# Five token blocks instead of four ahead of the expert loop, and six expert sums last on VectorE

**Profiler page.** How to read it: one execution, slowest core, us unless ns; L and a number is a source line. 1 busy time by engine, 2 the same in 40 slices (tenths; PEclk the granted TensorE clock), 3 DMA queues, 4 the chain that set the end, 5 groups by cost and what they waited for, 6 DMA issues and landing times.

```text
span 437.7 us, 8181 instructions
## 1 busy us (share of the span) xinstructions
PE 359.6 (82%) x2278; PEld 323.6 (74%) x2279; DVE 278.5 (64%) x666; ACT 219.5 (50%) x470; POOL 184.4 (42%) x172
## 2 busy tenths in 40 slices
PE   2795595999999409999999999999999799796605
PEld 2585474878787308999999999999988688675404
DVE  5988999696969303444444444544458797985294
ACT  2386455565757204555555555555465656644201
POOL 4133545778778750000000000000037788877892
PEclk9886578999999857999999999999999989999858
DMA  8996000811111111222222222222101211112133
GB/s 233 348 337 254 0 0 20 246 42 49 42 48 42 48 52 50 62 65 64 63 60 60 60 61 65 66 60 60 38 26 48 52 44 41 45 43 55 48 96 96
DMA packets 44322, 34.92 MB, mean 80 GB/s; under 512 B 5985, under 2 KB 39569, under 8 KB 44305
## 3 DMA queue, kind: packets, MB, share of 16 engines
q1 hardware_dynamic: 40208, 26.31, 19.8%
q0 software_dynamic: 4096, 8.40, 6.6%
HBM read 19.09 MB, written 15.60 MB: 79 GB/s over the span
## 4 chain that ended last, share of the span: by engine, by line
PE 37%; POOL 34%; issue 12%; DVE 12%; DMA 3%; ACT 1%; SPq 1%; POOLq 0%; DVEq 0%
POOL slots L510 16%; PE pair L811 11%; POOL up_hi L520 9%; POOL up_lo L520 7%; PE pair L794 6%; PE pair L802 5%; PE pair L795 5%; PE pair L796 5%; PE turned L776 3%; DVE xn L1134 2%; POOL up_lo L490 2%; DVE up_lo L1316 1%; DVE up_hi L1311 1%; DMA rec_room<-in_L_attn_w_gate_dram 1%; PE bytok L691 1%
## 5 line engine op out<-in xcount | busy, mean ns | idle before, releaser
L520 POOL DMA_INDIRECT up_hi<-moved,slot_i x32 | 38.6, 1205 | 171.5 <-DMA moved<-state 162.1
L510 POOL DMA_INDIRECT slots<-xn,slot_i x64 | 72.4, 1131 | 29.3 <-issue 29.3
L1421 DVE TENSOR_TENSOR act_e<-rec_room,pair 128x352 f32<-128x352 f32 x71 | 37.0, 522 | 50.0 <-ACT rec_room L1050 50.0
L811 PE MATMUL pair<-wd_sb,rec_room 128*128 x426 | 59.0, 275 | 0.7 <-ACT rec_room L1054 0.7
L811 PEld LDWEIGHTS pair<-wd_sb,rec_room 128*128 128x128 f32 x426 | 56.2, 191 | 0.9 <-issue 0.9
L956 ACT ACTIVATE act_room<-pair 128x512 f32<-128x512 f32 (+1 forms) x48 | 28.7, 598 | 50.5 <-PE pair L549 33.8
L1054 ACT ACTIVATE rec_room<-pair 128x384 f32<-128x384 f32 x71 | 34.9, 492 | 36.8 <-PE pair L802 36.8
L794 PE MATMUL pair<-up_hi,part_hi 128*128 x142 | 52.8, 372 | 0.0
L1050 ACT ACTIVATE rec_room<-pair 128x352 f32<-128x352 f32 x71 | 33.0, 465 | 36.1 <-PE pair L796 36.1
L1414 DVE TENSOR_TENSOR part_lo<-turned,part_hi 128x128 fp32r<-128x128 f32 x71 | 20.7, 292 | 46.4 <-ACT part_hi L1044 46.4
L795 PE MATMUL pair<-up_lo,part_hi 128*128 x142 | 46.3, 326 | 0.0
(11 more groups left out here) (166 smaller groups left out, 825.7 us busy)
## 6 DMA issues: line engine op xcount, KB each, us to landing
room<-slots SPq DMA_DIRECT2D x71, 64.0 KB, 1.8
moved<-state SPq DMA_DIRECT2D x71, 64.0 KB, 1.5
slots<-act_e SPq DMA_DIRECT2D x11, 384.0 KB, 6.6
room<-in_L_attn_x_dram SPq DMA_DIRECT2D x4, 512.0 KB, 4.5
out_dram<-up_hi SPq DMA_DIRECT2D x8, 256.0 KB, 2.3
results<-in_L_ffn_Wg_dram SPq DMA_DIRECT2D x1, 1408.0 KB, 6.9
results<-in_L_ffn_Wu_dram SPq DMA_DIRECT2D x1, 1408.0 KB, 10.7
wd_sb<-in_L_ffn_Wd_dram SPq DMA_DIRECT2D x2, 512.0 KB, 11.7
```

The source lines that it names most:

```text
L510: pool.indirect_dma_start(slots, bass.IndirectOffsetOnAxis(ap=slot_i[:, c, t : t + 1], axis=0), xn[:, t, :], None).then_inc(scattered, 16)
L520: pool.indirect_dma_start(got[c][:, t, :], None, moved, bass.IndirectOffsetOnAxis(ap=slot_i[:, c, t : t + 1], axis=0)).then_inc(gathered[f ...
L811: last = pe.matmul(pair[2][:, 1, 0:P], actT[:, j % 2, c * P : (c + 1) * P], wd_flat[:, bass.ds(e * (EC * P) + c * P, P)], start=(c == 0), ...
L1421: dve.tensor_tensor(act_e[:, j % 2, 0:I], silu_e[:, j % 2, :], pair[j % 2][:, 1, 0:I], ALU.mult).then_inc(e_act_done, 1)
```

**Old kernel.**

- median of the timed runs: 440.43 us
- span of the profiled execution: 437.7 us
- busy: TensorE / VectorE / ScalarE / GpSimd: 359.6 / 278.5 / 219.5 / 184.4 us
- scatters (L510, 64), mean of one: 72.4 us, 1131 ns
- gathers (L520, 32 into `up_hi`, 32 into `up_lo`), mean of one: 38.6 us, 1205 ns and 32.7 us, 1021 ns
- sums (L1311), slices of 128x128, shortest / median / longest: 336 / 344 / 1415 ns
- mean granted TensorE clock, 153 to 175 us / 175 to 322 us: 0.62 / 1.00
- projections on TensorE start, ahead of the loop: 81.73, 103.78, 125.82 us
- projections on TensorE start, behind the loop: 317.76, 340.91, 365.96, 390.09 us

**Task.**

```python
def _L0_attn_ref(x, ...):                      # x is the normalised input
    h = _rmsnorm(x, ln1_w)
    x_in = h @ w_in.T
    gate = jax.nn.sigmoid(h @ w_gate.T)
    a = jax.nn.sigmoid(a_param + x_in @ w_a.T)
    y = gate * _hawk_scan(x_in, a)             # new = a*state + sqrt(1 - a*a + 1e-8) * x_in
    x = x + y @ w_out.T
    h2 = _rmsnorm(x, ln2_w)
    mlp = jax.nn.silu(h2 @ w_mlp_gate.T) * (h2 @ w_mlp_up.T) @ w_mlp_down.T
    return x + mlp

def _L0_ffn_ref(hidden_states, ...):           # T = 4096 tokens, E = 8 experts, K = 2
    logits = x @ gate_w
    top_v, top_i = jax.lax.top_k(logits, K)
    top_p = jax.nn.softmax(top_v, axis=-1)
    ...
    g = jnp.einsum('th,ehi->tei', x, Wg)
    u = jnp.einsum('th,ehi->tei', x, Wu)
    d = jnp.einsum('tei,eih->teh', jax.nn.silu(g) * u, Wd)
    expert_out = jnp.einsum('te,teh->th', combine, d)
    shared = jax.nn.silu(x @ Sg) * (x @ Su) @ Sd
    return (expert_out + shared).reshape(b, s, h)

xn = _layernorm(x, axis=-1)
s = _L0_attn_ref(xn, ...)
g = _silu(_L0_ffn_ref(xn, ...))
x = x + s * g
```

**Patch.** The number of blocks ahead of the expert loop becomes 5, on all engines. Behind the loop three blocks are left. VectorE sums the expert results of block 0 within block 5, of block 1 within block 6, and of blocks 2 to 7 after the last MLP product of block 7. ScalarE takes the silus of blocks 2 to 7 after its part of block 7. GpSimd's program and the DMA queue's are the same.

```diff
-    HALF = NB // 2
+    FRONT = 5
...
-            with pe.Fori(1, HALF) as b:
+            with pe.Fori(1, FRONT) as b:
                 run_block(b)
...
-            pe.wait_ge(hT_lo_done, HALF + 2)
+            pe.wait_ge(hT_lo_done, FRONT + 2)
...
-            project(HALF)
+            project(FRONT)
             e_down(0, TILES - 1)
 
             pe.wait_ge(e_out_done, TILES + 3)
-            run_block(HALF, projected=1)
-            for b in range(HALF + 1, NB - 2):
+            run_block(FRONT, projected=1)
+            for b in range(FRONT + 1, NB - 2):
                 run_block(b)
             run_block(NB - 2, ahead=1)
             run_block(NB - 1, ahead=0)
...
                 if not ahead:
                     take_shared(b)
-                    silu_final(NB - 3)
-                    silu_final(NB - 2)
...
-            run_block(HALF)
+            run_block(FRONT)
             silu_final(0)
-            run_block(HALF + 1)
+            run_block(NB - 2, ahead=1)
             silu_final(1)
-            silu_final(2)
-            run_block(NB - 2, ahead=1)
-            silu_final(3)
-            silu_final(4)
             run_block(NB - 1, ahead=0)
-            silu_final(NB - 1)
+            for f in range(2, NB):
+                silu_final(f)
...
                 for j in range(2, IC):
                     mlp_product(b, j)
+                for f in tail_sums:
+                    add_experts(f)
...
-            run_block(HALF, late_sums=[0], state_free=tiles_stored)
-
-            run_block(HALF + 1, early_sums=[1], late_sums=[2])
-            run_block(NB - 2, ahead=1, early_sums=[3], late_sums=[4])
-            run_block(NB - 1, ahead=0, early_sums=[5], late_sums=[6, 7])
+            run_block(FRONT, late_sums=[0], state_free=tiles_stored)
+            run_block(NB - 2, ahead=1, late_sums=[1])
+            run_block(NB - 1, ahead=0, tail_sums=[2, 3, 4, 5, 6, 7])
             finish_last(NB - 2)
             make_s(NB - 1)
             finish_last(NB - 1)
```

More of the change, by code:

```diff
@@ L1037, in _ @@
             run_block(0, first=1)
-            with act.Fori(1, HALF) as b:
+            with act.Fori(1, FRONT) as b:
                 run_block(b)
@@ L1057, in _ @@
             e_hi(0, 1)
-            act.wait_ge(y_done, HALF + 1)
+            act.wait_ge(y_done, FRONT + 1)
             e_silu(0, 0)
@@ L1318, in add_experts, with run_block @@
                 last.then_inc(summed, 1)
-            def run_block(b, ahead=2, before=1, steps=None, early_sums=(), late_sums=(), state_free=None):
+            def run_block(b, ahead=2, before=1, steps=None, early_sums=(), late_sums=(), tail_sums=(), state_free=None):
                 dve.tensor_copy(h_tok[:, :, :], xn[:, bass.ds(b * BT, BT), :]).then_inc(x_tok_done, 1)
@@ L1407, in _ @@
             run_block(0, before=0, steps=[choose_second, place, find_slots, find_experts])
-            with dve.Fori(1, HALF) as b:
+            with dve.Fori(1, FRONT) as b:
                 run_block(b)
```

**Outcome.** The kernel now needs 0.7% more time.

The changed kernel takes 443.69 us (median, 442.13 to 444.35), the kernel before 440.43 us: ratio 1.007, 95% interval 1.005 to 1.0089. It is 0.7% slower. The profiled executions span 437.7 us before and 440.2 us after, so the traces show 2.5 of the 3.3 us; the rest lies within the spread of single executions.

The account below looks back on a forecast made before the run. Two chains set the end: GpSimd's scatter before the loop, its gathers and the tail after. A 3.5 us later loop, 3 to 4 us off the gathers and 4.7 us off the tail gave 435.5 us, range 432 to 440.

Parts of the forecast that it names:

- Block 4 fills the idle time ahead of the loop and delays the first gather by 3.5 us: Before the expert loop, block 4 fills TensorE's 17.4 us idle time; the loop's end and first gather come 3.5 us later.
- One block fewer beside the gathers takes 3 to 4 us off them, so the last lands when it does now: After the loop, three blocks instead of four run beside the 64 gathers, shortening their 92 us by 3 to 4 us.
- stretching beside busy blocks: In the gather phase, 64 undisturbed gathers take 80 us; about 11 of the 92 us was put down to busy blocks.
- The tail, a gain of 4.7 us: Behind the last gather: eight slices 10.2 us, two finishing pairs about 4, an addition 0.7, a store 2.75; span 433, not 437.7.
- The way to the other side: Block 4 stretched beside the scatter, loop 8 us late, gathers no shorter, tail's gain used up: 444 us; slower had chance 0.09.

**Why the prediction was wrong.**

The forecast was 435.5 us, 1.1% faster. Measured were 443.69, 0.7% slower. The main cause is one gather that GpSimd could not issue: it took 6.25 us instead of 0.95, because VectorE ran the sums of blocks 2 to 5 as 32 slices without a gap beside it, and all later gathers came 5.3 us late. With pauses of 0.7 to 1.3 us between the groups of eight slices, and nothing else changed, the kernel took 438.07 us; with a run of 64 slices one gather took 15.71 us and the kernel 451.73.

- **Block 4 fills the idle time ahead of the loop and delays the first gather by 3.5 us: right.** The first gather starts 3.74 us later, and 3.6 to 5.0 us later in the six further kernels that were run with five blocks ahead of the loop. The first tile is 4.4 us later; the loop returns 0.7 us of it. The granted clock around its start is 1.00 instead of 0.62, but no run separates the clock's part.
- **One block fewer beside the gathers takes 3 to 4 us off them, so the last lands when it does now: this step failed.** Its first half held. With five blocks in front and the sums left in groups of eight, the gathers took 85.0 us from the first start to the last, against 89.5 before. In the changed kernel they took 89.8, and the last started 4.05 us later. The forecast put the sums that it moved beside the gathers at nothing, and one held gather cost 5.3 us. It did know that VectorE's sums slow down beside GpSimd's products (1.26 us a slice instead of 0.34), and did not ask the converse.

  The trace of the kernel before could have told it. A product of 128x1024 and a group of eight sums on VectorE there, then the gather beside each:

```profile
325.41 1.23 DVE L1163 TENSOR_TENSOR rec_room<-decay 128x1024 f32<-128x1024 f32 x1
...
361.12 1.13 DVE L1311 SCALAR_TENSOR_TENSOR up_hi<-up_hi,p,results 128x128 f32<-128x128 f32 x4
362.17 1.12 DVE L1316 SCALAR_TENSOR_TENSOR up_lo<-up_lo,p,up_hi 128x128 f32<-128x128 f32 x4
```

```profile
325.80 1.68 POOL L520 DMA_INDIRECT up_hi<-moved,slot_i  x1 [0.30 <-issue]
...
361.76 2.36 POOL L520 DMA_INDIRECT up_lo<-moved,slot_i  x1 [0.30 <-issue]
```

  The product ends at 326.64 and its gather at 327.48, the sums at 363.29 and theirs at 364.12: 0.8 us behind, as in the changed kernel. All 13 gathers of the kernel before that took over 1.4 us end like this, 0.76 to 0.85 us behind a VectorE instruction, or a group of sums, with both inputs in SBUF, the engines' on-chip memory. Together they took 8.9 us more than 0.95 each. That is most of the 11 us that the forecast called stretching beside busy blocks; its price was VectorE's instructions of this form, not the number of blocks. No run changed the form alone, so that the two inputs in SBUF matter is read from the traces and not tested.
- **The tail, a gain of 4.7 us: only 1.6 us came.** The forecast gave 10.2 us to the last eight slices; they took 10.26. It read the sums of block 6 as standing there too; those had run at 405.17, and the sum, which counts eight slices, does not suffer. It gave 4.7 us to the two finishes and the addition behind them; they took 5.6, beside GpSimd's products. It let the end follow by a store, 2.75 us. But the last store landed 3.8 us behind VectorE (439.0), where before it landed 2.35 us behind it (434.95, 437.3). And GpSimd's drain at the program's end, which lasts 5.35 us after its last instruction, ended later still, at 440.0; before, it was over at 434.7. The span ended 1.2 us behind the landing of the last store, where before it ended 0.4 us behind it. From these numbers I estimate the missing 3.1 us as 0.9 on VectorE, 1.4 at the last store and 0.8 at the drain. With block 6's store ahead of block 5's the last store landed 1.0 us earlier behind VectorE, but the drain held the time at 443.71 us. Moving the two instructions that finish block 5 from GpSimd to idle time of VectorE shortens all three, and the kernel took 440.44 us.
- **The sum.** In the profiled executions the change adds 3.7 us at the loop and 0.3 in the gather phase (some 5 gained, 5.3 lost), and takes 1.6 off the tail where the forecast took 4.7: 2.5 us more. With the pauses and one block less on GpSimd, the kernel took 435.16 us, ratio 0.9885. That it meets the forecast's 435.5 is in part luck: this kernel also moves work that the change left where it was.
- **The way to the other side** that was named, a loop that starts 8 us late, did not happen (4.4).

The page "SBUF — State Buffer" of the Trainium skill, section "SBUF: two separate sides", describes an exclusive lock on a port pair that VectorE and GpSimd share. By the Trainium skill a VectorE instruction with two inputs in SBUF takes the pair only against a GpSimd instruction that reads SBUF, and GpSimd is locked out of writing a transfer's descriptors beside VectorE's two-port modes; of the two-input `tensor_tensor` it says that it did not stall a transfer. So the Trainium skill gives no clear ground to expect that such sums hold a gather. Here they held one, with GpSimd busy for 6.25 us and the DMA engines idle, and in the kernel before a `tensor_tensor` of 128x1024 with both inputs in SBUF held one for 1.68 us. The Trainium skill also has the lock held for one instruction; here the hold lasted over some twenty of 0.26 us, through to the end of the run. In both the measurement decides.

**What to carry to other kernels.**

Work moved "off the path" onto VectorE is not free while GpSimd issues indirect transfers: look for VectorE instructions with two inputs in SBUF beside the transfers, keep runs of them short, or let them wait for something now and then. An engine's last instruction is not its end: look at the drain that closes its program, and give the engine with the long drain its last work early. When a change shortens one tail, list what ends just behind it; here the last store and the drain took an estimated 2.2 us of the gain.

**What the runs showed of the hardware.**

- A gather of GpSimd caught beside a run of VectorE's sums waits for the end of the run and ends 0.8 us behind it: 6.25, 7.04 and 7.32 us beside 32 slices (the changed kernel, the one with a block less on GpSimd, the one with the stores in another order), 15.71 beside 64. Groups of eight with 0.7 us between them lengthen one by 0.14 us at most (1.08).
- Short work holds gathers too. In the kernel before, a gather took 1.68 us beside a single product of 128x1024 that lasts 1.23 us (325.80, ending 0.84 us behind it), and 2.36 and 1.53 us beside two groups of eight slices with other work of VectorE right ahead of them.
- VectorE need not be idle for the hold to end. The gather of 2.36 us ends 0.8 us behind the sums, though VectorE goes on at once with a product that has one input in PSUM, the matmuls' output memory. Between two scans of 1.27 us without a gap a gather was let go too (332.26, 1.47 us).
- The first gathers of a run pass: those that started 0.6 and 1.8 us into the run of 32 took 0.95 us, the one that started 3.1 us into it was held; in the run of 64 the one at 2.0 us was held. Which gather is caught stays open.
- Against GpSimd's own arithmetic it is VectorE that waits: a slice of 0.34 us takes about 1.27 us, the length of one GpSimd instruction, while GpSimd's take 1.26 to 1.31 us there, and up to 1.79 us beside VectorE's 512-wide finishes.
- GpSimd's drain at the program's end takes 5.35 us after its last instruction, in all eight traces; VectorE's takes 0.04 us (1670 ns from the start of an instruction of 1.63 us).
